# The last attention of a four-block chain: batches in one stream, and the norm's scales and shifts folded into the weights

## What was changed

The loop over batches is replaced by one unrolled stream of 190 steps on every engine, from step -32 to 157. Step s holds the first scores of step s (0 to 127, 32 to a batch), the second scores and exponentials of step s - 14, the values of step s - 16, and, at fixed places in each 32 steps, pieces of the next batch's prep and of an earlier batch's finish. Keys and values (kt, v) and the q stack stand twice, for odd and even batches; qt is refilled two rows at a time. The eight PSUM banks are dealt out anew: two pairs for first scores and all turned q and k, two single banks (before: three) for second scores, one for values, and one, p_x, for projections, turned outputs and the output product. In the prep, the sine products, the squares and the scaling by the inverse deviation go to GpSimd (the first and third from VectorE, the second from ScalarE); the first copy of turned q goes from VectorE to ScalarE; the root and its inverse are taken once for four tiles.

The norm stage writes one unscaled copy HT. Ahead of the stream the shifts are multiplied with the weights and added to the bias, and the scales are multiplied into the weights, so that q, k and v come from one HT and one weight tile. The GpSimd copies of a batch's HTq and HTkv are gone.

```diff
@@ attention2: constants and order @@
-    N1 = TB * C_HEADS
-    NP = N1 // 2
-    STEPS = NP + SECOND + LAG + 1
-    QUADS = 3
+    GROUP, PER_BATCH = 8, 32
+    GROUPS_ALL = 4 * BATCH
+    NP = PER_BATCH * BATCH
+    TURN, SECOND, LAG = 3, 14, 2
+    QUADS = 2
+    FIRST_STEP, LAST_STEP = -PER_BATCH, NP - PER_BATCH + 62
+
+    def turned_again(s):
+        return s // GROUP - 1 if s % GROUP == TURN and 0 <= s // GROUP - 1 < GROUPS_ALL else None
+
+    def turned_first(s):
+        return s // GROUP + 1 if s % GROUP == 4 and 0 <= s // GROUP + 1 < GROUPS_ALL else None
+
+    def tile_at(s, first, apart):
+
+        b, i = s // PER_BATCH + 1, s % PER_BATCH - first
+        t = i // apart
+        return b * TB + t if b < BATCH and i % apart == 0 and 0 <= t < TB else None
+
+    def group_at(s, after):
+        return (s - after) // GROUP if (s - after) % GROUP == 0 and 0 <= (s - after) // GROUP < GROUPS_ALL else None
+
+    def batch_at(s, after):
+        return (s - after) // PER_BATCH if (s - after) % PER_BATCH == 0 and 0 <= (s - after) // PER_BATCH < BATCH else None
+
+    KEYS_AT, PROJ_AT, V_AT, O_AT, A_AT, OUT_AT = 23, 0, 16, 29, 55, 58
+    pairs, singles = [], []
+    for s in range(FIRST_STEP, LAST_STEP):
+        if turned_again(s) is not None:
+            pairs.append(("again", turned_again(s)))
+        if 0 <= s < NP:
+            pairs.append(("max", s))
+        if turned_first(s) is not None:
+            pairs.append(("first", turned_first(s)))
+        if tile_at(s, KEYS_AT, 2) is not None:
+            pairs.append(("keys", tile_at(s, KEYS_AT, 2)))
+        if tile_at(s, PROJ_AT, 3) is not None:
+            singles.append(("qk", tile_at(s, PROJ_AT, 3)))
+        if tile_at(s, V_AT, 1) is not None:
+            singles.append(("v", tile_at(s, V_AT, 1)))
+        if group_at(s, O_AT) is not None:
+            singles.append(("o", group_at(s, O_AT)))
+        for k in range(KD):
+            if batch_at(s, A_AT + k) is not None:
+                singles.append(("a", batch_at(s, A_AT + k) * KD + k))
+        for half in range(2):
+            if batch_at(s, OUT_AT + half) is not None:
+                singles.append(("out", batch_at(s, OUT_AT + half) * 2 + half))
+    PAIR = {use: at for at, use in enumerate(pairs)}
...
@@ buffers @@
-        bank = [first[:, i, :] for i in range(4)]
-        bank += [st.enter_context(nc.psum_tensor(f"c_bank{i}", [P, SEQ], F32)) for i in range(4, 8)]
-        wq, wkv, wo, bias, bo, gain, cos, sin = c.c_w
+        second = [st.enter_context(nc.psum_tensor(f"c_second{i}", [P, SEQ], F32)) for i in range(2)]
+        p_x = st.enter_context(nc.psum_tensor("c_x", [P, SEQ], F32))
+        p_v = st.enter_context(nc.psum_tensor("c_pv", [P, SEQ], F32))
+        w, wo, bias, bo, gain, cos, sin = c.c_w
-        hq, hkv = sb("hq", [P, KD, SEQ]), sb("hkv", [P, KD, SEQ])
...
+        stack_q = (c.XN[:, :, :].rearrange("p (t a) (h n) -> p t (a h) n", t=TB, n=C_SLOT),
+                   sb("stack_q", [P, TB, C_HEADS, C_SLOT])[:, :, :, :])
...
-        kt = sb("kt", [P, C_PAIRS, SEQ], F32R)
+        kt = sb("kt", [P, 2, C_PAIRS, SEQ], F32R)
+        v_s = sb("v", [P, 2, TB, C_HEADS, 2 * C_HD])
...
@@ TensorE: when a buffer is free, and the two score products @@
+                def pair_free(use):
+
+                    if PAIR[use] < 2:
+                        return
+                    kind, n = pairs[PAIR[use] - 2]
+                    pe.wait_ge({"max": s_nm, "again": s_q2, "first": s_qe, "keys": s_ke}[kind], n + 1)
+
+                def single_free(use):
+
+                    at = singles.index(use)
+                    if at == 0:
+                        return
+                    kind, n = singles[at - 1]
+                    pe.wait_ge({"qk": s_bq, "v": s_bv, "o": s_at, "a": s_af, "out": s_ye}[kind], n + 1)
+
+                def project(kind, n):
+                    single_free((kind, n))
+                    cols = slice(0, W2) if kind == "qk" else slice(W2, 3 * DIM)
+                    for k in range(KD):
+                        x = pe.matmul(p_x[:, 0:cols.stop - cols.start], c.HT[:, k, n * P:(n + 1) * P], w[:, k, cols],
+                                      start=(k == 0), stop=(k == KD - 1))
+                    x.then_inc(s_pqk if kind == "qk" else s_pv0, 1)
...
+                def scores(f):
+                    b, grp = f // PER_BATCH, f // GROUP
+                    t, j = f % GROUP // 2, grp % 4 * 2 + f % 2
+                    if f % GROUP == 0:
+                        pe.wait_ge(s_qe, grp + 1)
+                    if f % PER_BATCH == 0:
+                        pe.wait_ge(s_ke, (b + 1) * TB)
+                    pair_free(("max", f))
+                    to = two_banks(("max", f))
+                    for half in range(2):
+                        rows = slice(64 * half, 64 * half + 64)
+                        x = pe.matmul(to[:, half, :], qt[rows, j, t * P:(t + 1) * P], kt[rows, b % 2, j, :],
+                                      start=True, stop=True)
+                    x.then_inc(s_s1, 1)
+
+                def scores_t(g):
+                    b, grp = g // PER_BATCH, g // GROUP
+                    k, j = g % GROUP // 2, grp % 4 * 2 + g % 2
+                    if g % GROUP == 0:
+                        pe.wait_ge(s_q2, grp + 1)
+                    if g >= 1:
+                        pe.wait_ge(s_ex, 2 * g)
+                    for half in range(2):
+                        rows = slice(64 * half, 64 * half + 64)
+                        x = pe.matmul(second[half][:, :], kt[rows, b % 2, j, k * P:(k + 1) * P], qt[rows, j, :],
+                                      start=True, stop=True)
+                    x.then_inc(s_s2, 1)
+
+                def values(quad):
+                    grp, k = quad // TB, quad % TB
+                    b = grp // 4
+                    pe.wait_ge(s_ex, 4 * quad + 4)
+                    if k == 0:
+                        pe.wait_ge(s_oe, grp)
+                        pe.wait_ge(s_bv, (b + 1) * TB)
+                    for h in range(4):
+                        x = pe.matmul(p_v[32 * h:32 * h + 32, :], v_s[:, b % 2, k, grp % 4 * 4 + h, :], pt[:, quad % QUADS, h, :],
+                                      start=(k == 0), stop=(k == TB - 1))
+                    x.then_inc(s_pv, 1)
...
@@ TensorE: the stream, in place of Fori over batches with prep, passes and finish @@
-                with pe.Fori(0, BATCH) as b:
-                    prep(b)
-                    passes(b)
-                    finish(b)
+                for s in range(FIRST_STEP, LAST_STEP):
+                    if turned_again(s) is not None:
+                        pe.wait_ge(s_nl, turned_again(s) + 1)
+                        turn_q("again", turned_again(s), s_tr2)
+                    if 0 <= s < NP:
+                        scores(s)
+                    if turned_first(s) is not None:
+                        grp = turned_first(s)
+                        if grp % 4 == 0:
+                            pe.wait_ge(s_hi, grp + 4)
+                            pe.wait_ge(s_lo, grp + 4)
+                            if grp >= 8:
+                                pe.wait_ge(s_clear, grp // 4 - 1)
+                        turn_q("first", grp, s_trq)
+                    if tile_at(s, KEYS_AT, 2) is not None:
+                        turn_keys(tile_at(s, KEYS_AT, 2))
+                    if tile_at(s, PROJ_AT, 3) is not None:
+                        project("qk", tile_at(s, PROJ_AT, 3))
+                    if tile_at(s, V_AT, 1) is not None:
+                        project("v", tile_at(s, V_AT, 1))
+                    if group_at(s, O_AT) is not None:
+                        turn_o(group_at(s, O_AT))
+                    for k in range(KD):
+                        if batch_at(s, A_AT + k) is not None:
+                            turn_a(batch_at(s, A_AT + k) * KD + k)
+                    for half in range(2):
+                        if batch_at(s, OUT_AT + half) is not None:
+                            out(batch_at(s, OUT_AT + half) * 2 + half)
+                    g = s - SECOND
+                    if 0 <= g < NP:
+                        scores_t(g)
+                    m = g - LAG
+                    if 0 <= m < NP and m % 2 == 1:
+                        values(m // 2)
@@ VectorE: the fold ahead of the stream @@
+                for i, b in enumerate((q_b, kv_b)):
+                    for k in range(KD):
+                        x = dve.tensor_copy(shift[:, i, k, :], b[:, k:k + 1].to_broadcast([P, P]))
+                x.then_inc(s_wide, 1)
+                dve.wait_ge(s_bw, 1)
+                for k in range(KD):
+                    dve.tensor_scalar(w[:, k, 0:DIM], w[:, k, 0:DIM], q_g[:, k:k + 1], None, ALU.mult)
+                    x = dve.tensor_scalar(w[:, k, DIM:], w[:, k, DIM:], kv_g[:, k:k + 1], None, ALU.mult)
+                x.then_inc(s_fold, 1)
+                dve.tensor_tensor(bias[:, 0:W2], p_x[:, :], bias[:, 0:W2], ALU.add)
```

(205 more changed lines are left out.)

368 lines of the change are left out of this document (132 added, 236 removed).

## What the kernel has to compute

```python
q = (layernorm(x, ln_q_g, ln_q_b) @ Wq + bq).reshape(b, c, 16, 16).transpose(0, 2, 1, 3)
kv = (layernorm(x, ln_kv_g, ln_kv_b) @ Wkv + bkv).reshape(b, c, 2, 16, 16)
k, v = kv[:, :, 0].transpose(0, 2, 1, 3), kv[:, :, 1].transpose(0, 2, 1, 3)
q = apply_rotary(q * 16 ** -0.25, x)      # pairs turned by the position's angle, times the norm of x
k = apply_rotary(k * 16 ** -0.25, x)
qn = layernorm(q, ln_h_g, ln_h_b)         # per head of 16
kn = layernorm(k, ln_h_g, ln_h_b)
att = softmax(einsum('bhqd,bhkd->bhqk', qn, kn) / sqrt(16))
a = einsum('bhqk,bhkd->bhqd', att, v).transpose(0, 2, 1, 3).reshape(b, c, 256)
return a @ Wo + bo
```

## Baseline

| what | before |
|---|---|
| time, median of 3 runs | 2865.11 us (2864.5 to 2866.74) |
| the profiled execution | 2874.59 us, span 2872.4 us |
| TensorE busy over the span | 2343.5 us (82%) |
| VectorE busy | 1704.7 us (59%) |
| ScalarE busy | 1284.7 us (45%) |
| GpSimd busy | 1312.5 us (46%) |
| mean granted TensorE clock of the run | 0.908 |
| first projection of the last attention, batch 0 | starts at 1933.9 us |
| the same of batch 3 | starts at 2341.1 us |

### Profiler output for the unedited kernel

How to read it: one execution, slowest core, us unless ns; L and a number is a source line. 1 busy time by engine, 2 the same in 40 slices (tenths; PEclk the granted TensorE clock), 3 DMA queues, 4 the chain that set the end, 5 groups by cost and what they waited for, 6 DMA issues and landing times. The chain is left out here.

```text
span 2872.4 us, 42222 instructions
## 1 busy us (share of the span) xinstructions
PE 2343.5 (82%) x12088; PEld 1564.5 (54%) x12088; DVE 1704.7 (59%) x5428; ACT 1284.7 (45%) x3719; POOL 1312.5 (46%) x1245
## 2 busy tenths in 40 slices
PE   6999999974999999999994999714856657599992
PEld 5888888862555555555553665412322323467661
DVE  7666776656767767767763433276565646553334
ACT  3444444433666666566663444312544435243331
POOL 3444444432555555556551588623021220128885
PEclk9999999996999999999996899956969687699996
DMA  5000000011000000000006355420000000425554
GB/s 162 16 15 15 15 5 10 15 37 52 1 1 1 1 1 1 1 1 1 1 1 240 61 85 87 80 70 0 1 0 0 0 0 0 149 64 86 86 86 112
DMA packets 72548, 112.05 MB, mean 39 GB/s; under 512 B 11505, under 2 KB 59377, under 8 KB 71985
## 3 DMA queue, kind: packets, MB, share of 16 engines
q0 software_dynamic: 30336, 42.73, 9.2%
q1 hardware_dynamic: 37824, 63.15, 6.3%
q10 hardware_dynamic: 4224, 4.19, 0.4%
HBM read 80.69 MB, written 36.32 MB: 41 GB/s over the span
## 5 line engine op out<-in xcount | busy, mean ns | idle before, releaser
L1059 POOL TENSOR_TENSOR b_sm<-b_sm,b_rden 128x128 f32<-128x128 f32 (+3 forms) x512 | 355.6, 722 | 357.4 <-DVE b_rden L1012 357.4
L952 ACT ACTIVATE b_sm<-b_sm,b_mn 128x128 f32<-128x128 f32 (+3 forms) x512 | 285.0, 569 | 22.9 <-DVE b_mn L1004 22.0
L943 ACT ACTIVATE b_pt<-b_t 128x128 f32<-128x128 f32 (+3 forms) x512 | 196.0, 439 | 144.9 <-PE b_t L883 144.5
L1004 DVE CUSTOM_DVE_ANT_0 b_sm<-b_f,maskB 128x128 f32<-128x128 f32 (+3 forms) x512 | 233.5, 489 | 3.3 <-issue 2.2
L873 PE MATMUL b_f<-b_k,b_q 64*128 64x128 f32 (+3 forms) x1024 | 209.9, 486 | 29.1 <-DVE b_prod L993 14.7
L993 DVE SCALAR_TENSOR_TENSOR b_prod<-b_f,b_sin 32x512 f32<-32x512 f32 x320 | 219.8, 687 | 4.3
L1428 POOL DMA_INDIRECT XN<-rows,m_slots x158 | 158.2, 1001 | 94.0 <-issue 47.2
L883 PE MATMUL b_t<-ident,b_sm 128*128 128x128 f32 x1280 | 194.6, 283 | 0.9 <-ACT b_pt L943 0.8
L883 PEld LDWEIGHTS b_t<-ident,b_sm 128*128 128x128 f32 x1280 | 143.4, 141 | 87.3 <-issue 60.5
L409 POOL TENSOR_TENSOR a_q<-a_prod 128x512 f32<-128x512 f32 x64 | 81.8, 1278 | 228.5 <-DVE a_prod L355 228.5
L2010 DVE TENSOR_REDUCE c_nm<-c_first 128x2 f32<-128x1024 f32 x128 | 149.8, 1219 | 35.2 <-PE c_first L1801 35.2
(11 more groups left out here) (277 smaller groups left out, 5442.7 us busy)
## 6 DMA issues: line engine op xcount, KB each, us to landing
WM<-in_m_w_dram SPq DMA_DIRECT2D x4, 3072.0 KB, 17.3
WM<-in_m_w_dram SPq DMA_DIRECT2D x4, 2432.0 KB, 14.2
acc<-in_zeros_dram SPq DMA_DIRECT2D x3, 2176.0 KB, 15.9
n_part<-acc SPq DMA_DIRECT2D x12, 512.0 KB, 7.1
a_wa<-in_a_wa_dram SPq DMA_DIRECT2D x8, 512.0 KB, 4.7
b_w<-in_b_w_dram SPq DMA_DIRECT2D x1, 3072.0 KB, 10.0
XN<-rows,m_slots POOLq DMA_INDIRECT x158
X<-in_x_dram SPq DMA_DIRECT2D x4, 512.0 KB, 5.6
```

Source lines behind the costliest of these rows:

```text
L943: act.activation(pt[:, M % 2, head, 0:t + 1, t * P:(t + 1) * P], back_bank(("t", S, head))[:, 0:keys(t)].rearrange("p (k n) -> p k n", n=P ...
L952: act.activation(sm[:, s, 0:keys(t)], sm[:, s, 0:keys(t)], ACT.Exp, scale=-1.0, bias=mn[:, s:s + 1], accum_out=den[:, s:s + 1]).then_inc(s ...
L1004: dve.tensor_tensor_reduce(sm[:, s, 0:keys(t)], front_bank(("s", S, head))[:, 0:keys(t)], mask[:, SEQ - keys(t):SEQ], 1.0, -3 * NEG, ALU.a ...
L1059: pool.tensor_tensor(sm[:, s, 0:keys(t)], sm[:, s, 0:keys(t)], rden[:, s:s + 1].to_broadcast([P, keys(t)]), ALU.mult).then_inc(s_pn, 1)
```

## Measured

The edit saved 3.3% of the run time.

| what | before | after |
|---|---|---|
| time, median of the runs taken together | 2865.93 us (2864.5 to 2876.43) | 2773.49 us (2766.07 to 2782.3) |
| ratio, 95% interval | 1 | 0.9671 (0.9634 to 0.9708) |
| the profiled execution | 2874.59 us | 2782.3 us |
| stage: first projection of batch 0 to the end of the last bias | 1933.9 to 2459.5, 525.6 us | 1936.1 to 2364.6, 428.5 us |
| TensorE busy in the whole run | 2343.5 us | 2342.3 us |

The kernel got faster by 92 us, clearly, and by less than the range of the prediction allowed (2708 to 2768 us). The two profiled executions differ by 92.3 us. The stage explains it: 97.1 us less inside it, less 2.2 us of a later start and 2.8 us behind it (412.9 us from its end to the end of the span before, 415.7 after).

A forecast was written before the change was run, and what follows sets the result against it. Latency bounds the old kernel, then the busiest engine each batch. Prep 57, three batches 261, last batch 68, finish 9, fold balanced: 395 to 400 us for 535 to 540, so 2733; predicted 2735 us, range 2708 to 2768.

The forecast's parts named there:

- the main mechanism: Attention stage: prep and finish of three batches leave the path and run in the steps; chance of faster 0.96.
- Prep of batch 0 exposed, 57 us: Start of the stream: the first batch's prep still stands alone and costs 57 us.
- The engines' busy time: Per batch in the stream: TensorE 74 us, VectorE about 66, ScalarE about 62, GpSimd about 39.
- Three batches at 87 us, 261 in all: Three batches in the stream: about 87 us each, 2.7 us a step, 261 us together.
- uneven steps and two banks for three: Stream steps: unequal loads, in-order engines and two banks where three were, allowed for in about 87 us a batch.
- The last batch "68 as before", and a finish of 9 us: End of the stream: last batch without a prep beside it, 68 us as before, then last finish 9 us.
- The fold "about 5, balanced by the dropped copies": Ahead of the stream: folding the weights costs about 5 us, balanced by the norm stage's eight dropped copies.
- "535 to 540 us stood" there: Attention stage of the kernel before: taken to last 535 to 540 us, to become 395 to 400.
- 130 to 135: Whole kernel: about 130 to 135 us saved from 2865 us, giving 2733 us.
- The way to the other side: Stream steps: engines' work adds up, 4.2 us a step, three batches 403 us, kernel about 2875; chance of slower 0.03.

## Afterwards

### Why the prediction missed

The kernel got faster by 92 us because the batches no longer stand one behind another. Before, the prep of each batch (57 us for the first, with TensorE busy for 25 of them), its finish, the steps at its start that have only first scores and the drain at its end (the steps that have only second scores) all stood alone; now those of three batches run beside a neighbour's steps. The attention stage fell from 525.6 to 428.5 us. The run that shows it is the changed kernel with that overlap alone taken away, which took 2944.6 us, against 2773.5 us with it and 2871.6 us for the kernel before. The direction and the main mechanism were right. The forecast of 2735 us was 38 us too low, and the time lies outside its range of 2708 to 2768 us.

**Prep of batch 0 exposed, 57 us.** It took 52.1 us (1936.1 to 1988.2).

**The engines' busy time.** TensorE was forecast at 74 us a batch with the clock up, and 75 to 76 were measured, at 0.96 to 0.98. VectorE was put at 66 us and had 61, ScalarE at 62 and had 55. GpSimd was put at 39 us and had 35; it was said to have three operations of 1.4 us a tile, but the trace before has 32 of them for 16 tiles, two a tile.

**Three batches at 87 us, 261 in all.** They took 81.1, 94.5 and 93.1 us, 268.7 in all. The first is shorter because its first 14 steps have no second scores beside them. Full batches took 93 to 94 us. One reason seen in the trace is that TensorE is held up in a few places. Timeline of the changed kernel where the root is taken:

```profile
2209.00 1.28 ACT L1938 ACT_TABLE_LOAD   x1
2210.29 0.40 ACT L1938 ACTIVATE c_std<-c_ssq,eps 128x128 f32<-128x128 f32 x1
2210.71 1.28 ACT L1980 ACT_TABLE_LOAD   x1
2210.73 0.95 DVE L2075 RECIPROCAL c_rstd<-c_std 128x128 f32<-128x128 f32 x1 [3.27 <-ACT c_std L1938]
2211.60 0.36 DVE L2040 TENSOR_TENSOR c_v<-c_x,c_bias 128x256 f32<-128x256 f32 x1
...
2212.01 1.13 PE L1802 MATMUL c_x<-c_wqkv,HT 128*128 128x256 f32 x4 [2.73 <-DVE c_v L2040]
```

ScalarE loads the root's table and then the exponential's again, 1.28 us each. VectorE waits 3.3 us for the root, and behind it in its order stands the read of a projection, for which TensorE waits 2.7 us. The Trainium skill, "ScalarE: Activation LUTs", section "What ACT_TABLE_LOAD costs", gives about 1283 ns for such a load; the trace agrees with 1.28 us. Two more waits of 1.95 us each come where turned keys have to wait for a q copy on ScalarE. These three sum to 6.6 us. The bank that second scores lost, at 0.26 us a step (see the last batch below), would make 8 us a batch, an estimate. The forecast named both, uneven steps and two banks for three, and sized them together 7 us a batch too small; no run tells one from the other.

**The last batch "68 as before", and a finish of 9 us: the step that failed.** These 77 us were 107.7 (2256.9 to 2364.6), 31 us too few and the largest part of the miss of 38 us. The forecast carried the old price of a last batch into a kernel with fewer banks. The last batch before took 75.6 us: 45.1 in its 32 steps with first scores, 20.8 in the drain (2429.0 to 2449.8), 9.7 in the finish. Now these are 61.5, 29.2 and 17.0, so all three parts grew. (The finish counts from the end of the last exponential.) Four things were left out of the term.
- The change takes one of the three banks for second scores away. The prediction mentions it and gives it no price in this term. In the kernel before, with that bank alone taken away, the whole took 49 us more (2920.7 against 2871.6), with 0.26 us more in each step that has both kinds of scores and 0.39 us in each of the drain. For the last batch, with 32 and 14 such steps, that is an estimate of 8 and 5 us.
- A step of the last batch has other work beside its first scores: the second scores of the batch before it in its first 14 steps, finish pieces of other groups and the first turn (transpose) of q. Its first eight steps took 15.05 us (2256.9 to 2271.95), 1.88 us each, where a step in the middle of the passes took 1.46 before. All 32 took 16.4 us more than before, of which some 8 are the bank's by the estimate above; the other 8 were not isolated.
- The last finish has one bank for everything. Before, its turned outputs and products went to several. Timeline of the changed kernel:

```profile
2352.98 0.60 ACT L1988 ACTIVATE c_products<-c_x 128x512 f32<-128x512 f32 x1 [5.48 <-PE c_x L1876]
...
2353.72 0.96 PE L1876 MATMUL c_x<-ident,c_a_t 128*128 128x128 f32 x4 [0.78 <-ACT c_products L1988]
...
2355.46 3.75 PE L1886 MATMUL c_x<-c_wo,c_products 128*128 128x256 f32 x8 [0.78 <-ACT c_products L1988]
2359.26 0.69 DVE L2114 TENSOR_TENSOR Y<-c_x,c_bo 128x512 f32<-128x512 f32 x1 [7.08 <-PE c_x L1886]
...
2360.09 3.75 PE L1886 MATMUL c_x<-c_wo,c_products 128*128 128x256 f32 x8 [0.88 <-DVE Y L2114]
```

  And of the kernel before:

```profile
2456.03 2.82 PE L1851 MATMUL c_bank<-c_wo,c_a_f 128*128 128x256 f32 x12
2456.15 0.42 DVE L2043 TENSOR_TENSOR Y<-c_bank,c_bo 128x256 f32 x1 [0.89 <-PE c_bank L1851]
2457.10 0.38 ACT L1925 ACTIVATE c_a_f<-c_bank 128x256 f32<-128x256 f32 x1 [0.70 <-PE c_bank L1851]
2457.24 0.42 DVE L2043 TENSOR_TENSOR Y<-c_bank,c_bo 128x256 f32 x1 [0.66 <-PE c_bank L1851]
```

  Before, TensorE went on while the others read; now it waits each time until the bank has been read. With the clock held up by useless turns the finish still took 14.0 us, against 9.7, so some 4 us of it are not the clock's. No run gives the finish its banks back, so that they are the bank's is read from the waits and not shown.
- The clock fell to half in the drain. Timeline of the changed kernel there:

```profile
2341.02 0.79 PE L1848 MATMUL c_second<-c_qt,c_kt 64*128 64x512 f32 x2 [1.18 <-ACT c_pt L1980]
2341.74 0.20 PEld L1860 LDWEIGHTS c_pv<-c_pt,c_v 128*32 128x32 f32 x8 [0.43 <-issue]
2341.74 1.93 PE L1860 MATMUL c_pv<-c_pt,c_v 128*32 128x512 f32 x8
```

The same two products took 0.49 us and the eight value matmuls 1.06 us at 2322 us. With useless turns filling TensorE's waits the clock stayed at 1.00, and the 46.2 us from the last maximum to the end were 40.7, one execution of each. So the clock costs some 5.5 us. The Trainium skill, "TensorE: Matmul & The Clock Gate", Part 1, says that the low clock is the default and that activity releases it; the run with useless turns agrees. With the drain's second scores dealt to four banks in turn the same stretch took 33.6 us, where the kernel before needed 30.5 us for its drain and finish (2429.0 to 2459.5); its drain alone was then back at 20.2 us (2326.7 to 2346.9). Added up as estimates, the bank explains 13 us of what the last batch took more, the clock 5 to 6, the finish beside the clock 4, and 8 stay open.

**The fold "about 5, balanced by the dropped copies".** The first shift product starts at 1928.2 us, 5.7 us before the old first projection, so the simpler norm stage gave about that much. The fold then holds the engines until 1936.1 us, 7.9 us. Net 2.2 us later, and 2 us of the miss.

**"535 to 540 us stood" there.** It was 525.6. I had taken 2341.1 us, in the table ahead of the prediction, for the first projection of batch 3; it is that batch's fourth tile, and the first starts at 2328.5 us. A batch took 131.5 us before on average, not 135. That made the old stage 9 to 14 us too long. The account closes so: 395 us were forecast against some 537, which is 142 us, and the prediction put it at 130 to 135. From 142 go about 11 us for the old stage, 31 for the last batch, 8 for the three before it and 2 for the fold, 5 come back from the shorter prep, and 3 were lost behind the stage: 92 us.

**The way to the other side.** The forecast named one way to end slower than before, the engines' work adding up within a step. It did not: that would have needed 4.2 us a step, and a full batch's steps took 2.9.

The same accounts fit the kernel with the overlap taken away: 73 us over the kernel before, of which 49 are the missing bank by the run that has it alone. The remaining 24 us were not taken apart; the finish is among them, which for its first batch took 12.9 us from the copy of the last values (2062.84 to 2075.73), where the last one before took 8.4 (2451.05 to 2459.45).

### What to carry to other kernels

Work that moves under a loop is paid in the buffers it takes from the loop. Before counting a step, or a finish, at its old price, count the banks that are left for it, and measure the old kernel with that many. When a pipeline is made longer, price its end separately: there the work of the neighbouring batch has run out, engines take turns, and TensorE's clock may drop just where the chain is most exposed. And read a row's "last start" as the last piece of a batch, not its first.

### What the runs showed of the hardware

- The granted clock fell to half with no long gap. In the drain of the changed kernel TensorE was busy for 4.05 of 6 us at 2326 to 2332 us at a clock of 1.00, its waits none longer than 1.2 us, and its clock was 0.62 in the next 6 us and 0.50 after. In the kernel before, 4.28 of 6 us in the drain went with 1.00 to the end, and in its two-bank variant 17.56 of 27.8 us (63%) did too. So nearly the same busy share stood beside both levels of the clock.
- Useless turns of the identity held the clock at 1.00 through drain and finish (TensorE busy for 23.77 of 26.7 us and for 13.22 of 14 us). Two drain steps at full clock took 0.24 us longer for them, and the stretch as a whole 5.5 us less.
- Stages that were the same in all kernels ended 7 to 9 us earlier in two of six profiled executions, which is about as much as two of the experiments here were after, the one with useless turns and the one with more banks in the drain. Comparing stage by stage showed what medians did not.
